# Expert layers: a ScalarE copy ahead of the high part, a regrouped normalisation, a moved lead and a later last residual

## The diff under test

In every step that has a copy of the turned row, ScalarE now does this copy ahead of the high part of a later expert's input instead of behind it. VectorE normalises pieces 0, 1 and 2 in step 3 and piece 3 in step 4, where it was two and two. In the lead, the first step (it begins with the normalisation of the first chunk) stands behind head 2 instead of head 5 of the last sequence but one; steps 1 to 4 stand one head later than before; and TensorE's first turn belongs to step 1 instead of step 0, so that it is behind head 8. The last chunk's residual and statistics of the first expert layer are done ahead of head 5 of sequence step 0 instead of head 14 of step -1.

```diff
-LEAD = {(NSEQ - 2, 5): (0,), (NSEQ - 2, 7): (1,), (NSEQ - 2, 9): (2,), (NSEQ - 2, 11): (3,), (NSEQ - 2, 13): (4,),
+LEAD = {(NSEQ - 2, 2): (0,), (NSEQ - 2, 8): (1,), (NSEQ - 2, 10): (2,), (NSEQ - 2, 12): (3,), (NSEQ - 2, 14): (4,),
         (NSEQ - 1, 7): (5,), (NSEQ - 1, 10): (6,), (NSEQ - 1, 13): (7,)}
...
-FF_LEAD = {"x_turn": 0, "xt_sb": 1, "logits": 2, "best": 2, "index": 2, "masks": 2, "exp": 4, "sums": 4, "gates": 4}
+FF_LEAD = {"x_turn": 1, "xt_sb": 1, "logits": 2, "best": 2, "index": 2, "masks": 2, "exp": 4, "sums": 4, "gates": 4}
...
-                for m, km, next_e in inputs(n, k, e):
-                    high(m, km, next_e)
                 for m, km in turned(n, k, e, "xt_sb"):
                     act.wait_ge(xt_mm.sem, xt_mm.upto(m))
                     if km >= 2:
 
                         act.wait_ge(xe_lo_pool.sem, xe_lo_pool.upto(m - 2, low_of(E)[1]))
                     act.activation(xt[:, km % 2, :], T, ACT.Copy).then_inc(xt_sb.sem, 1)
+                for m, km, next_e in inputs(n, k, e):
+                    high(m, km, next_e)
...
                 if k + 2 < NCH and e in FF["norm"]:
-                    normalise(n + 2, (0, 1) if e == FF["norm"][0] else (2, 3))
+                    normalise(n + 2, (0, 1, 2) if e == FF["norm"][0] else (3,))
...
-            if n == -1 and h == 14 and preceding:
+            if n == 0 and h == 5 and preceding:
                 preceding(Step(None, 0, NCH), NCH)
```

## What the kernel has to compute

```python
def _L0_ffn_ref(x, gate_w, w1, w2, w3, w1s, w2s, w3s):
    xt = x.reshape(bs * slen, dim)
    logits = xt @ gate_w.T
    scores = jax.nn.softmax(logits, axis=1)
    top_scores, sel = jax.lax.top_k(scores, TOP_K)          # 2 of 8 experts
    ...
    for e in range(NUM_EXPERTS):
        m = (eid == e)[:, None]
        xe = jnp.where(m, routed_in, 0.0)                   # row times its gate
        h = jax.nn.silu(xe @ w1[e]) * (xe @ w3[e])
        out_routed = out_routed + jnp.where(m, h @ w2[e], 0.0)
    hs = jax.nn.silu(xt @ w1s[0]) * (xt @ w3s[0])           # the shared expert
    out = hs @ w2s[0]
    return out.at[token_idx].add(out_routed)

x = x + attn_a(layernorm(x)); x = x + ffn(layernorm(x))
x = x + attn_b(layernorm(x)); x = x + ffn(layernorm(x))
```

## The kernel as it stood

| | |
|---|---|
| median of 3 runs | 936.07 us (934.92 to 939.77) |
| the profiled execution's own time | 938.77 us |
| its span | 936.9 us |
| mean granted TensorE clock | 0.947 |
| PE busy | 830.4 us (89%) |
| PEld busy | 578.8 us (62%) |
| DVE busy | 697.6 us (74%) |
| ACT busy | 555.4 us (59%) |
| POOL busy | 573.9 us (61%) |
| chain that ended last | PE 49%, DVE 22%, POOL 11%, issue 10%, ACT 4% |

### One profiled run, no edit

The page is one execution under the profiler, slowest core; times in us unless marked ns, Lnnn a source line. Parts: engine busy times, 40 slices in busy tenths (PEclk is TensorE's granted clock), DMA queues, the critical chain, the costliest instruction groups (busy, mean ns, idle before and its releaser), DMA issues.

```text
span 936.9 us, 21558 instructions
## 1 busy us (share of the span) xinstructions
PE 830.4 (89%) x6976; PEld 578.8 (62%) x6976; DVE 697.6 (74%) x1916; ACT 555.4 (59%) x888; POOL 573.9 (61%) x666
## 2 busy tenths in 40 slices
PE   2799999987899999998789898898868889999998
PEld 1455555544687777787455555555534577777786
DVE  7588777785677777775778988889874587777764
ACT  1688887874544444444478888888864444444443
POOL 4677766681566676746347675767632776666652
PEclk8899999997999999999599999999985799999999
DMA  7000000001122222230000000000001122333331
GB/s 210 17 2 2 2 1 0 1 2 46 47 91 91 92 91 91 89 92 1 1 2 4 2 1 1 1 1 1 3 2 47 46 86 96 103 101 96 99 109 40
DMA packets 35702, 42.35 MB, mean 45 GB/s; under 512 B 5936, under 2 KB 18992, under 8 KB 35632
## 3 DMA queue, kind: packets, MB, share of 16 engines
q1 hardware_dynamic: 34048, 40.85, 14.3%
q10 hardware_dynamic: 1584, 0.62, 0.2%
HBM read 38.83 MB, written 2.36 MB: 44 GB/s over the span
## 4 chain that ended last, share of the span: by engine, by line
PE 49%; DVE 22%; POOL 11%; issue 10%; ACT 4%; DMA 3%; DVEq 1%; ACTq 0%; POOLq 0%
PE psum L1375 9%; DVE s_mxs L1137 6%; PE psum L394 6%; PE psum L1337 4%; PE psum L1338 4%; PE psum L1339 4%; DVE f_xe L1502 4%; PE psum L857 3%; POOL s_inv L1091 3%; PE psum L825 3%; PE psum L364 3%; PE psum L425 3%; PE psum L380 2%; PE psum L1393 2%; POOL s_rot L1106 2%
## 5 line engine op out<-in xcount | busy, mean ns | idle before, releaser
L1460 POOL TENSOR_TENSOR f_xe_lo<-f_xe,f_xe_hi 128x512 fp32r<-128x512 f32 x96 | 123.5, 1287 | 145.6 <-ACT f_xe_hi L1434 145.6
L1434 ACT ACTIVATE f_xe_hi<-f_xe 128x512 fp32r<-128x512 f32 x128 | 80.8, 631 | 207.9 <-DVE f_xe L1502 207.9
L1137 DVE TENSOR_REDUCE s_mxs<-psum 128x4 fp32r<-128x1024 f32 x128 | 155.8, 1219 | 30.4 <-PE psum L842 29.0
L1518 DVE TENSOR_TENSOR f_h<-psum,f_g 128x512 f32<-128x512 f32 x144 | 99.1, 688 | 88.4 <-ACT f_g L1419 70.2
L1375 PEld LDWEIGHTS psum<-w,f_h 128*128 128x128 f32 x1152 | 146.0, 191 | 29.7 <-DVE f_h L1518 21.4
L998 ACT ACTIVATE s_probs<-psum 128x1024 f32<-128x1024 f32 x128 | 131.2, 1025 | 50.0 <-PE psum L825 48.4
L1375 PE MATMUL psum<-w,f_h 128*128 128x128 f32 x1152 | 157.1, 279 | 3.8 <-DVE f_h L1518 2.5
L495 ACT ACTIVATE s_probs<-psum 128x1024 f32<-128x1024 f32 x128 | 126.0, 1023 | 28.8 <-PE psum L380 28.2
L1337 PE MATMUL psum<-f_xe_hi,w_hi 128*128 128x512 f32 x288 | 127.0, 441 | 1.1 <-POOL f_xe_lo L1460 1.1
L1338 PE MATMUL psum<-f_xe_hi,w_lo 128*128 128x512 f32 x288 | 114.4, 397 | 0.0
L1339 PE MATMUL psum<-f_xe_lo,w_hi 128*128 128x512 f32 x288 | 113.9, 396 | 0.0
(11 more groups left out here) (179 smaller groups left out, 1557.9 us busy)
## 6 DMA issues: line engine op xcount, KB each, us to landing
f_gt<-gates SPq DMA_DIRECT2D x128, 256.0 KB, 3.2
x<-in_x SPq DMA_DIRECT2D x8, 256.0 KB, 6.0
out<-x SPq DMA_DIRECT2D x8, 256.0 KB, 2.3
w<-in_w SPq DMA_DIRECT2D x3, 512.0 KB, 5.7
s_qt<-s_mt SPq DMA_DIRECT2D x32, 8.0 KB
rope_cos<-in_rope_cos SPq DMA_DIRECT2D x1, 256.0 KB, 3.6
rope_sin<-in_rope_sin SPq DMA_DIRECT2D x1, 256.0 KB, 3.5
gates<-f_sg SPq DMA_DIRECT2D x16, 16.0 KB
```

The lines of the kernel that those rows point to most:

```text
L1137: dve.tensor_reduce(mxs[:, km % 2, p, r:r + 2, :, c:c + 1].bitcast(F32R), room(km, i).rearrange("p (r j s) -> p r j s", r=2, j=2), AX.X, A ...
L1460: pool.tensor_tensor(xe_lo[:, ring(e), :], src, xe_hi[:, ring(e), :], ALU.subtract).then_inc(xe_lo_pool.sem, 1)
```

## A guess before measuring

The prediction took TensorE's waits at chunk turns and lead stalls, and its lowered clock, as the recoverable time: 9 us chunks, 4 us stalls, 3 us clock, nothing for the residual; 16 us, 936 to 920 us, range 908 to 931.

## Measured

Faster: a run takes 3.4% less time than it did.

The changed kernel took 905.1 us (median; 901.2 to 908.7) against 936.5 us for the kernel before on the same chip: a ratio of 0.9658, 95% interval 0.963 to 0.9687. The profiled execution took 901.2 us.

The account below looks back on a forecast made before the run.

Parts of the forecast that it names:

- both places: The chunks of the expert layers, counted at 9 us, and the lead of both expert layers, with stalls of 7.3 us.
- three terms of the sum: Expert-layer chunks 9 us; leads 4 us for stalls and 3 us for the clock; last chunk's later residual nothing.
- the price of the turn: At the turn of the next chunk's rows: TensorE's waits of 8.9 and 3.7 us, 12.6 together, counted as 9.
- waits for the next hidden row: In the expert chunks: some of the 12.6 us of removed waits comes back this way, so 9 us counted.
- most of the second wait: At the chunk's turn: normalising three pieces before GpSimd's next subtraction takes most of TensorE's 3.7 us for VectorE's last piece.
- 4 for the stalls: Leads of both expert layers: first-turn waits of 7.3 us go, VectorE's unchanged work delays attention's own steps; 4 us.
- 3 for the clock: After the second lead's stall: clock at 0.50 for 35 us, some 15 us recoverable; other gaps remain, 3 us counted.
- the forecast's slower case: Both leads: long normalisation makes a new gap, clock falls some 10 us sooner, costing about 10 us; 941 us, slower 0.04.
- the work only changes its place: Last chunk's later residual: VectorE work leaves one stretch where TensorE waits and enters another; gain nothing.

## Looking back

### Why the prediction was too small

The forecast was 936 to 920 us with a range of 908 to 931; the change gave 905. The direction and both places were right, and three terms of the sum were too small; all three missed to the same side. Done alone on the kernel before (936.5 us, 31 us slower than the changed one), the reordering inside the chunks gave a ratio of 0.9818, the moved lead 0.9866 and the later residual 0.9967. Their product is 0.9654, and the whole measured 0.9658: 17, 12.6 and 3 us. Each ratio is known to 0.2 to 0.4% only, so that the runs can't tell to better than a few us whether the parts help or hinder each other.

**The chunks: 9 us forecast, 17 measured. This is the main cause of the outcome and the largest part of the miss.** The step that failed is the price of the turn. The forecast took the profile's list of TensorE's waits at the turn of the next chunk's rows (8.9 us for ScalarE's copy, 3.7 us for VectorE's last piece) as all that could be won, and then took a quarter off. With the copy's order and the grouping of the pieces changed and nothing else, the kernel won 17 us (13 to 21; 20 by the medians). From start to start a chunk of the first expert layer shrank from 24.70 to 23.00 us:

| TensorE, start to start | before | after |
|---|---|---|
| product by w2, to the turn | 1.47 | 1.00 |
| turn | 0.41 | 0.36 |
| products behind the turn, to the logits | 2.53 | 1.47 |
| logits | 0.91 | 0.81 |

That is 1.68 us, and the listed waits at the same turn were 0.32 + 0.89 = 1.21 us. A wait in the list begins at the modelled end of the last matmul, which lies behind the moment at which the next one could have started: the product by w2 is listed with 1.16 us, and the turn can follow 1.00 us behind its start. That hid 0.15 us in front of the turn and 0.17 in front of the logits; the other 0.15 us are the turn and the logits themselves, longer behind a wait. Together 0.47 us in each turn were not in the list. The Trainium skill (Perfetto Trace Analysis, section "Per-instruction lifecycle: what the profiler-reported window actually captures") says that TensorE's end times are estimated by the profiler and not observed; the 1.16 us listed against the 1.00 us after which the next matmul starts agree with it.

The deduction for "waits for the next hidden row" was wrong as well, since the change shortened the ring on which those rows hang, the closed chain of instructions in which each waits for the one in front of it. In an ordinary step VectorE's hidden row and scaling and ScalarE's high part and silu follow one another in 2.58 us, longer than the 2.30 us that TensorE needs from step to step when nothing holds it. Here is such a ring in the kernel before, from one hidden row (L1518) over the scaling (L1502), the high part (L1434) and the silu (L1419) to the next:

```profile
328.07 0.69 DVE L1518 TENSOR_TENSOR f_h<-psum,f_g 128x512 f32<-128x512 f32 x1 [0.76 <-ACT f_g L1419]
328.68 0.80 DVE L1502 TENSOR_TENSOR f_xe<-f_gt,f_xt 128x512 f32<-128x512 f32 x1
...
329.51 0.63 ACT L1434 ACTIVATE f_xe_hi<-f_xe 128x512 fp32r<-128x512 f32 x1 [1.47 <-DVE f_xe L1502]
330.05 0.58 ACT L1419 ACTIVATE f_g<-psum 128x512 f32<-128x512 f32 x1
...
330.66 0.69 DVE L1518 TENSOR_TENSOR f_h<-psum,f_g 128x512 f32<-128x512 f32 x1 [0.72 <-ACT f_g L1419]
```

So at the turn it is not enough to serve TensorE sooner. With the copy's order changed and nothing else, the kernel won only 6 us (ratio 0.9934), though the logits came 0.98 to 1.06 us sooner behind ten of the twelve turns: the interval between silus at the turn went from 4.62 to 4.15 us. With the pieces regrouped too it went to 3.08 us. The regrouping, which the forecast named for "most of the second wait" of 0.3 us, carried the greater part, 17 - 6 = 11 us, added to the copy's new order; the two numbers are known to some 4 and 2 us, and the regrouping was not run without the copy.

What the traces show of the late pieces is a collision that stood in the trace before: two pieces took 1.56 us beside a GpSimd subtraction of 1.27 us. So it was in all twelve chunks that are prepared beside the steps: the last piece started 0.05 to 0.09 us behind the start of the subtraction, took 1.29 to 1.31 us and ended 0.1 us behind it, where a piece beside nothing takes 0.34. In the changed kernel the last piece starts 0.2 us ahead of that subtraction (327.71 against 327.91 us) and takes 0.34 us, in all twelve. That is 12 x 0.96 = 11.5 us of VectorE's time. It was on the ring in eleven of the twelve: there VectorE had no gap from the piece to the scaling for which ScalarE waited. The regrouping gave 11 us. No run took the collision away without also moving a piece, so that its share is read from the traces and not measured by itself. The Trainium skill (SBUF — State Buffer, section "SBUF: two separate sides") states that VectorE and GpSimd share a pair of ports under an exclusive lock: a VectorE instruction in a two-port mode or with two inputs in SBUF, or a GpSimd instruction, keeps the pair for its whole length if it starts first, and the other is blocked. The piece of 1.30 us, which started second and ended 0.1 us behind the subtraction, and the piece of 0.34 us, which started first, agree with it; that GpSimd was blocked in turn can't be seen, as its subtraction is listed with 1.27 us in both cases.

**The leads: 7 us forecast (4 for the stalls, 3 for the clock), 12.6 measured (9 to 16).** That a stall of TensorE and a lower clock behind it go together was right; the sum of the two was too small, and how the miss is shared between them is only partly known. When 30 and 20 matmuls whose result is thrown away were put into the two stalls of the kernel before, with the order of work kept, the kernel took 4 us less (2 to 7), and the mean granted clock rose from 0.950 to 0.959. So the clock does cost time, and the 3 us forecast for it lie within what the filler shows. With the lead moved instead the mean clock was as high, 0.960, and the kernel won 12.6 us, some 8 more. The stretch of the second lead, in the profiled execution of each kernel:

| second lead | us | granted clock |
|---|---|---|
| kernel before | 46.1 | 0.59 |
| only the chunks changed | 45.6 | 0.59 |
| only ScalarE's copy changed | 45.6 | 0.59 |
| only the residual changed | 44.1 | 0.68 |
| stalls filled | 40.5 | 0.82 |
| lead moved alone | 40.0 | 0.68 |
| whole change, residual put back | 36.2 | 0.80 |
| whole change | 34.0 | 0.87 |

At the same clock (0.68) the moved lead took 4.1 us less than the stalled one, and at 0.80 against 0.82 it took 4.3 us less than the filled one. So about 4 us are the part of the stall and of the order of work in this lead. The rest of the 12 us between the first and the last line, some 8 us, goes with the clock: in the changed kernel the same 268 matmuls were busy 10.1 us less than before. Why the clock recovers sooner in one execution than in another was not settled, and neither was where the rest of the moved lead's 12.6 us comes from. In the first lead the stall did not go, it moved: TensorE waited 2.8 us for VectorE's attention output instead of 4.3 us for the turn, because the four pieces that VectorE normalises there had become slower, not faster (4.71 us against 3.82), three of them beside shorter GpSimd instructions and the last again beside a long one. First the kernel before, then the changed one:

```profile
209.91 3.82 DVE L1530 TENSOR_SCALAR f_xn<-x,mean,rstd 128x128 f32<-128x128 f32 x4
...
209.03 4.71 DVE L1530 TENSOR_SCALAR f_xn<-x,mean,rstd 128x128 f32<-128x128 f32 x4
```

TensorE in the changed kernel:

```profile
214.37 1.09 PE L434 MATMUL psum<-identity,s_ot 128*128 128x128 f32 x4 [2.80 <-DVE s_an L640]
215.25 1.06 PE L1387 MATMUL psum<-identity,f_xn 128*128 128x128 f32 x4
```

It is the gap of which the forecast's slower case spoke, in which the long normalisation, now in a head where attention is fed by VectorE, stalls TensorE anew. It was shorter than the one it replaced, and in the second lead no wait was longer than 2.1 us.

**The residual: nothing forecast, 3 us measured.** Alone it gave a ratio of 0.9967 (0.9945 to 0.9989). The forecast's step was that the work only changes its place. Done alone, the change took away a wait of 2.2 us where TensorE was starved at the start of the second attention (0.4 us were left, with a new one of 1.5 us two steps later); where the work went, VectorE had room, since TensorE's waits on its maxima fell rather than rose (from 32.5 to 29.5 us in all). It did not raise the mean granted clock (0.950 over ten executions, as before). That the passage shrank by 5.9 us in the profile of the changed kernel is not this part's doing alone: without the residual's move it was still 2 us shorter than before, and 6.8 us of it ran at the lower clock in the changed kernel where 27.3 had. The rest of the split is open.

### What to carry to other kernels

Price a wait of TensorE from start to start of its groups, and look for the ring of other engines that sets the step: here it repeated in 2.58 us against TensorE's 2.30, and the reordering was worth most where it shortened that ring. Look for VectorE instructions of the same shape that take 1.30 us in one place and 0.34 in another, and for a GpSimd instruction beside them: here a start 0.2 us ahead of it instead of 0.06 us behind was enough. A stall of TensorE may be charged again in its clock behind it: filling two stalls of 4.3 and 3.0 us with idle work made the kernel 4 us faster. And compare stretches at the same granted clock before giving a gain to the order of work: the same stretch, unchanged, took 44.1 us at 0.68 and 46.1 at 0.59.

### What the runs showed of the hardware

- A VectorE tensor_scalar of 128x128 float32 from SBUF to SBUF took 0.34 us alone and 1.29 to 1.31 us (12 cases) when a GpSimd subtraction of 128x512 had started 0.05 to 0.09 us ahead of it; it then ended 0.1 us behind the subtraction. Beside the long GpSimd subtraction of the weights in the first lead (128x1152, 2.61 us) one piece took 2.65 us, and beside three GpSimd instructions of 0.72 to 0.82 us in the changed kernel one piece each took 0.76 to 0.77 us; that, more than the amount of work, was the stall of 4.3 us and is the one of 2.8 us.
- A VectorE product of two SBUF operands of 128x512 took 0.68 us alone. With 0.24, 0.35, 0.95 and 1.12 us of a GpSimd subtraction still to run (the third in the kernel with the copy alone, the others in the kernel before) it took 0.79, 0.90, 1.50 and 1.67 us: each time what was left of the subtraction and 0.55 us. Beside GpSimd's powers of 128x8, which last 1.7 us each, it took 0.67 to 0.70 us in all 37 cases. So in these traces it is not enough that GpSimd is busy with SBUF operands, and the powers held this product up in no case.
- Work that produces nothing can pay: 50 matmuls whose result is thrown away, put into two stalls of TensorE, made the kernel 4 us faster, a ratio of 0.9954 (0.9928 to 0.9981).
